# A selective scan in 32 steps a chunk: the carry added by TensorE, the exps four units ahead, the dt path first

## The diff under test

TensorE adds the first values to column 0 of `in_ps` itself, as a matmul of the identity with the carry product, in the same bank after the outer products; ScalarE's put goes, and with it the separate first outer product (`du0_d`, `du0_b`, `b_col` and their transfers). `decay` becomes a ring of 8, and the exps and A*dt run four units ahead instead of two. In each step A*dt stands ahead of the sums. `a_diag` is stored in half the columns, and an A*dt matmul reads 32 rows instead of 64. The rank-16 projection, dt and its splits move to earlier steps, B and C behind them; stores and reloads move with them. One activation table set is loaded by hand after the two Silus. The output tail moves to later steps.

```diff
-NDEC = 4
+NDEC = 8
+AHEAD = 4
+NFIRST = 4
...
# SyncE, front
-                if k == 20:  # du0_d store
-                if k == 22:  # dt_d store, then two du0_b loads
+                if k == 15:  # dt_d store
-                if k == 12:  # bp_d store
+                if k == 16:
-                if k == 14:  # b_lhs load
+                if k == 18:
-                if k == 25:  # up_d store, 8 transfers
+                if k == 19:
-                if k == 24:  # load_dt(r, 0)
+                if k == 22:
-                if k == 28:  # load_u(r, 0)
+                if k == 25:
-            step, k == 0:    # load_dt(r, 1)
+                if k == 28:
...
# TensorE
+            def add_carry(c, k):
+                pe.wait_ge(first_ready.sem, first_ready.at(c, k // 2))
+                for b in range(2):
+                    last = nc.tensor.matmul(in_ps[:, k % 2, b, :, 0], ident[:, :],
+                                            first_b[:, k // 2 % NFIRST, k % 2, b, :],
+                                            start=False, stop=True, skip_group_check=True)
                 last.then_inc(outer_ready.sem, 1)
...
-                        rows = slice(b * 64, (b + 1) * 64)
-                        last = nc.tensor.matmul(arg_ps[:, b, j, :], a_diag[rows, v * NJ + j, :],
+                        rows = slice(b * 64 + v // 8 * 32, b * 64 + (v // 8 + 1) * 32)
+                        last = nc.tensor.matmul(arg_ps[:, b, j, :], a_diag[rows, v % 8 * NJ + j, :],
                                                 dt_rhs[rows, s, (v % UG) * NJ + j, :], start=True, stop=True)
...
             def step(c, r, k, first, last):
                 outer(c, r, k)
+                add_carry(c, k)
+                arg(c, k + AHEAD)
                 if k >= 5:
                     add_states(c, k)
                 if k == 23:
                     pe.wait_ge(xpre_ready.sem, xpre_ready.all(c + 2))
                     turn_y(c, 0)
-                arg(c, k + 2)
...
# ScalarE
-            def put(c, k):
-                act.wait_ge(first_ready.sem, first_ready.at(c, k // 2))
-                act.wait_ge(outer_ready.sem, outer_ready.at(c, k))
-                nc.scalar.activation(in_ps[:, k % 2, :, :, 0], first_b[:, k // 2 % 2, k % 2, :, :],
-                                     ACT.Copy).then_inc(put_ready.sem, 1)
...
-                put(c, k)
...
-                if k in (0, 10) or (k == 4 and not first):
-                    pass
-                elif k in (1, 11):
-                    exps(c, k + 1)
-                    exps(c, k + 2)
-                else:
-                    exps(c, k + 2)
+                if k != 4 or first:
+                    exps(c, k + AHEAD)
...
                     nc.scalar.activation(z_raw[:, :, :], z_raw[:, :, :], ACT.Silu).then_inc(z_ready.sem, 1)
+                    nc.scalar.preload_act_table_set("natural_log_exp_and_others")
...
# VectorE
-                dve.wait_ge(put_ready.sem, put_ready.at(c, k))
+                dve.wait_ge(decay_ready.sem, decay_ready.at(c, k))
+                dve.wait_ge(outer_ready.sem, outer_ready.at(c, k))
...
# GpSimd
-                nc.gpsimd.tensor_tensor(to, at, of, ALU.mult).then_inc(kept.sem, 1)
-                ...
-                nc.gpsimd.tensor_tensor(to, to, of[:, v // UG, v % UG:v % UG + 2, :, :],
-                                        ALU.add).then_inc(first_ready.sem, 1)
+                nc.gpsimd.tensor_tensor(to, at, of, ALU.mult).then_inc(first_ready.sem, 1)
...
-                    first_values(c, r, k + 1, first and k + 1 < VU)
+                    first_values(c, k + 3, (first and k + 3 < VU) or (last and k + 3 >= STEPS))
```

More of the change, by code:

```diff
@@ L36 @@
 SC = 1.0 - SB * SB
-NDEC = 4
-NWEIGHTS = 18
+NDEC = 8
+AHEAD = 4
+NFIRST = 4
+NWEIGHTS = 17
 class Count:
@@ L79, in build @@
         up_d = nc.dram_tensor("up_d", (2, 2 * NP, T, DP * 2), bf16, kind="Internal").ap()
-        du0_d = nc.dram_tensor("du0_d", (2, NS, DI), fp32, kind="Internal").ap()
         w_in_sb = sb("w_in_sb", [P, NK, 2 * DI])
         w_c_sb = sb("w_c_sb", [P, ND, 2 * DS])
-        w_b_sb = sb("w_b_sb", [P, ND, 2 * DS])
+        w_b_sb = sb("w_b_sb", [P, ND, DS])
         w_r_sb = sb("w_r_sb", [P, ND, DTR])
@@ L195, in build @@
         cd_projected = count("cd_projected", 1)
+        r_projected = count("r_projected", 1)
+        r_copied = count("r_copied", 1)
         cd_copied = count("cd_copied", 1)
@@ L291, in _ @@
         def _(sp):
-            ahead(sp, [x_loaded, b_stored, b_loaded, dt_stored, *dt_loaded, u_stored, *u_loaded, du0_stored,
-                       du0_loaded, res_loaded, o_stored])
+            ahead(sp, [x_loaded, b_stored, b_loaded, dt_stored, *dt_loaded, u_stored, *u_loaded, res_loaded,
+                       o_stored])
             sp.wait_ge(zeroed, 1)
@@ L373, in front @@
             def front(c, r, k, opens):
-                if k == 12:
+                if k == 15:
+                    sp.wait_ge(dt_rests.sem, dt_rests.all(c))
+                    for part in range(3):
+                        for s in range(NS):
+                            sp.dma_start(dt_d[r, part, s].rearrange("(k p) t -> p k t", p=P),
+                                         dt_part[:, part, :, s * TS:(s + 1) * TS]).then_inc(dt_stored.sem, 16)
+                if k == 16:
                     sp.wait_ge(b_rests.sem, b_rests.all(c))
@@ L385, in front @@
                                      bp_d[r].rearrange("q t n s -> (q t) n s")).then_inc(b_loaded.sem, 16)
-                if k == 20:
-                    sp.wait_ge(du_copied.sem, du_copied.all(c))
-                    sp.dma_start(du0_d[r], du_t[0::TS, :, :].rearrange("p k d -> p (k d)")).then_inc(du0_stored.sem, 16)
-                if k == 22:
[L390 to L398, removed]
-                if k == 24:
+                if k == 19:
+                    sp.wait_ge(u_rests.sem, u_rests.all(c))
+                    for pair, (part, _) in enumerate(PAIRS):
+                        sp.dma_start(up_d[r, pair::NP].rearrange("e t d -> t e d"),
+                                     u_part[:, part, :, :].rearrange("p (e d) z -> p e (d z)", e=2)).then_inc(u_stored.sem, 16)
+                if k == 22:
                     sp.wait_ge(dt_stored.sem, dt_stored.all(c))
@@ L403, in front @@
                 if k == 25:
[L404 to L407, removed]
-                if k == 28:
                     read = now(sp, outer_ready.at(c - 1, 23))
@@ L412, in front, with step @@
                     load_u(r, 0)
-            def step(c, r, k, first, last):
-                if k == 0:
+                if k == 28:
                     sp.wait_ge(arg_ready.sem, arg_ready.all(c - 1))
                     load_dt(r, 1)
+            def step(c, r, k, first, last):
                 if k in (1, 9, 17):
@@ L422, in tail @@
             def tail(c, r, q, k, order, drained):
[L423 removed]
+                if k == 2:
                     sp.wait_ge(zeroed, 1)
@@ L445, in _ @@
             sp.wait_ge(u_loaded[0].sem, u_loaded[0].all(NSEQ * NQ))
-            sp.wait_ge(du0_stored.sem, du0_stored.all(NSEQ * NQ))
-            sp.wait_ge(du0_loaded.sem, du0_loaded.all(NSEQ * NQ))
+            sp.wait_ge(dt_loaded[1].sem, dt_loaded[1].all(NSEQ * NQ))
         @block.tensor
         def _(pe):
-            ahead(pe, [outer_ready, arg_ready, y_done, y_turned, xn_turned, x_projected, z_projected, cd_projected,
-                       dt_projected, du_turned, out_projected])
+            ahead(pe, [outer_ready, arg_ready, y_done, y_turned, xn_turned, x_projected, z_projected, r_projected,
+                       cd_projected, dt_projected, du_turned, out_projected])
             pe.wait_ge(weights_loaded, 16 * NWEIGHTS)
@@ L511, in prime @@
             def prime():
-                arg(0, 0)
-                arg(0, 1)
+                for k in range(AHEAD):
+                    arg(0, k)
             def step(c, r, k, first, last):
                 outer(c, r, k)
+                add_carry(c, k)
+                arg(c, k + AHEAD)
                 if k >= 5:
@@ L533, in early @@
             def early(c, q, k, order, begins, opens=False):
-                if k == 14:
+                if k == 15:
                     pe.wait_ge(xn_ready.sem, xn_ready.all(c))
-                    pe.wait_ge(relu_ready.sem, relu_ready.all(c - 1))
-                    if not opens:
-                        pe.wait_ge(o_copied.sem, o_copied.all(c - 3))
+                    pe.wait_ge(du_copied.sem, du_copied.all(c - 1))
                     for kk in range(NK):
@@ L544, in early @@
                     pe.wait_ge(xnT_ready.sem, xnT_ready.all(c))
-                    pe.wait_ge(du_copied.sem, du_copied.all(c - 1))
+                    if not opens:
+                        pe.wait_ge(o_copied.sem, o_copied.all(c - 3))
                     project(0, 0, x_projected)
@@ L563, in front @@
                     for d in range(ND):
```

(103 more changed lines are left out.)

111 lines of the change are left out of this document (38 added, 73 removed).

## What the kernel has to compute

```python
x1 = layernorm(x); xz = x1 @ W_in.T                       # 256 -> 2*512
xc, z = split(xz); xc = silu(causal_conv4(xc) + conv_b)   # 512 channels
dt, B, C = split(xc @ W_x.T, [16, 80])                    # rank 16, 64 states, 64 states
dt = softplus(dt @ W_dt.T + b_dt);  A = -exp(A_log)       # 512 x 64
for t in range(4096):                                     # the scan, per channel d and state s
    h = exp(dt[t, :, None] * A) * h + (dt[t] * xc[t])[:, None] * B[t, None, :]
    y[t] = (h * C[t]).sum(-1)
y = (y + xc * D) * silu(z)
out = x + layernorm(y @ W_out.T)                          # both orders added
```

## Baseline

| | before |
|---|---|
| median of three runs | 26464.33 us |
| profiled execution, its own time | 26484.97 us |
| its span | 26483.1 us |
| mean granted TensorE clock | 0.856 of full |
| PE busy | 18136.5 us (68%), 547472 matmuls |
| VectorE busy | 20065.8 us (76%) |
| ScalarE busy | 16335.6 us (62%) |
| GpSimd busy | 11714.8 us (44%) |
| chain that ended last | issue 26%, SPq 20%, PE 18%, POOL 16%, DMA 10%, DVE 7%, ACT 3% |

### Its profile

One profiled execution on the slowest core, in us unless ns is written; L12 is line 12 of the kernel. 1 busy time (PEld: TensorE's weight loads), 2 busy tenths in 40 slices (PEclk: granted clock), 3 DMA queues, 4 the chain that ended last, 5 costly groups with the idle time before them and its releaser, 6 DMA issues.

```text
span 26483.1 us, 1270070 instructions
## 1 busy us (share of the span) xinstructions
PE 18136.5 (68%) x547472; PEld 15283.6 (58%) x547472; DVE 20065.8 (76%) x9234; ACT 16335.6 (62%) x35378; POOL 11714.8 (44%) x19500
## 2 busy tenths in 40 slices
PE   5666666666666666666666666666666666666666
PEld 5555555555555555555555555555555555555555
DVE  6777777777777777777777777777777777777777
ACT  5666666666666666666666666666666666666666
POOL 3444444444444444444444444444444444444444
PEclk8888888888888888888888888888888888888888
DMA  2222222222222222222222222222222222222222
GB/s 67 65 70 66 71 67 70 68 66 70 66 70 66 70 67 68 69 66 72 65 70 67 66 70 66 72 66 70 66 70 67 67 70 66 70 66 68 69 66 70
DMA packets 3677289, 1803.75 MB, mean 68 GB/s; under 512 B 1864308, under 2 KB 3605364, under 8 KB 3671815
## 3 DMA queue, kind: packets, MB, share of 16 engines
q1 hardware_dynamic: 3671814, 1721.49, 23.3%
HBM read 1011.56 MB, written 708.84 MB: 65 GB/s over the span
## 4 chain that ended last, share of the span: by engine, by line
issue 26%; SPq 20%; PE 18%; POOL 16%; DMA 10%; DVE 7%; ACT 3%; POOLq 1%; ACTq 0%; DVEq 0%
DMA up_d<-u_part 7%; DVE h L835 6%; SPq L406 6%; PE y_ps L498 5%; PE in_ps L468 5%; SPq L356 4%; SPq L362 4%; PE arg_ps L484 3%; SPq L393 3%; DMA u_diag<-up_d 2%; POOL first_b L887 2%; ACT decay L645 2%; POOL gated L1024 2%; POOL series L972 2%; SPq L397 2%
## 5 line engine op out<-in xcount | busy, mean ns | idle before, releaser
L835 DVE TENSOR_TENSOR_SCAN h<-decay,in_ps 128x1024 f32<-128x1024 f32 x8192 | 19828.7, 2477 | 6227.3 <-PE y_ps L498 4696.6
L645 ACT ACTIVATE decay<-arg_ps 128x1008 f32<-128x1008 f32 x8194 | 9118.9, 1113 | 3218.3 <-PE arg_ps L484 3151.8
L468 PE MATMUL in_ps<-u_diag,b_lhs 128*128 128x64 bf16 x131072 | 5805.5, 202 | 5004.7 <-DMA u_diag<-up_d 2548.3
L468 PEld LDWEIGHTS in_ps<-u_diag,b_lhs 128*128 128x128 bf16 x131072 | 4994.4, 104 | 5939.0 <-issue 3571.2
L887 POOL TENSOR_TENSOR first_b<-first_a,carry 128x32 f32<-128x32 f32 x4032 | 1170.4, 290 | 13397.5 <-ACT first_a L646 13397.5
L498 PE MATMUL y_ps<-h,w_y 128*32 128x64 f32 x262144 | 6160.0, 241 | 132.9 <-ACT w_y L661 127.8
L484 PE MATMUL arg_ps<-dt_rhs,a_diag 64*128 64x64 bf16 x131104 | 3656.3, 200 | 2992.3 <-ACT first_a L646 2554.1
L638 ACT ACTIVATE in_ps<-first_b 128x16 f32<-128x16 f32 x8192 | 1625.5, 198 | 6410.3 <-PE in_ps L468 5021.5
L498 PEld LDWEIGHTS y_ps<-h,w_y 128*32 128x32 f32 x262144 | 4683.5, 119 | 620.8 <-ACT w_y L661 159.4
L484 PEld LDWEIGHTS arg_ps<-dt_rhs,a_diag 64*128 64x128 bf16 x131104 | 2625.2, 100 | 4032.4 <-ACT first_a L646 3004.0
L646 ACT ACTIVATE first_a<-arg_ps 128x16 f32<-128x16 f32 x8194 | 1606.6, 196 | 0.0
(11 more groups left out here) (100 smaller groups left out, 16246.6 us busy)
## 6 DMA issues: line engine op xcount, KB each, us to landing
up_d<-u_part SPq DMA_DIRECT2D x2056, 256.0 KB, 3.7
u_diag<-up_d SPq DMA_DIRECT2D x8200, 64.0 KB, 2.3
dt_rhs<-dt_d SPq DMA_DIRECT2D x4104, 64.0 KB
dt_d<-dt_part SPq DMA_DIRECT2D x1542, 64.0 KB, 2.1
b_lhs<-bp_d SPq DMA_DIRECT2D x514, 128.0 KB
du_b<-du_d SPq DMA_DIRECT2D x514, 128.0 KB
xt<-in_x SPq DMA_DIRECT2D x516, 64.0 KB, 3.6
bp_d<-b_part SPq DMA_DIRECT2D x2056, 16.0 KB, 1.8
```

The lines of the kernel that those rows point to most:

```text
L468: last = nc.tensor.matmul(in_ps[:, k % 2, b, :, n * TB:(n + 1) * TB].rearrange("p j (t z) -> p t j z", z=2), b_lhs[:, r, (k // VU) * TB + ...
L645: nc.scalar.activation(decay[:, k % NDEC, :, :, 1:TS], arg_ps[:, :, :, 1:TS], ACT.Exp)
L835: nc.vector.tensor_tensor_scan(h[:, g % 2, :, :, u].rearrange("p a t -> p (a t)"), decay[:, k % NDEC, :, :, :].rearrange("p b j t -> p (b ...
```

## Forecast, written ahead of the run

The bound was a loop between two in-order engines, VectorE's scans idling 6227.3 us. Gains of 9.5 + 4 + 6 - 2 = 17.5 us a chunk, times 256 = 4480 us, give about 21980 us; likeliest 21900, range 20900 to 23400.

## Timing with the edit

The edit cost 2.5% of the run time.

The changed kernel takes 27117.15 us (median of four runs, 27037.72 to 27251.11) against 26460.25 us before: a ratio of 1.0253, 95% interval 1.0212 to 1.0295. It is slower by 2.5%. The profiled execution has a span of 27249.3 us; the mean granted clock of TensorE went from 0.856 to 0.721.

A forecast was written before the change was run, and what follows sets the result against it.

The forecast's parts named there:

- TensorE's new load: Two fp32 products a step on TensorE, nearly as full as VectorE and two buffers apart: a loss of 2 us a chunk.
- Its price: fp32 128x128 group on TensorE: 1200.0/8256 = 0.145 us average, as a bound 2400 us on top of 18136 us busy.
- 10.57 us gap at the chunk's first step: VectorE idle from SyncE's late u store and the load behind it; earlier store removes about 9.5 us a chunk.
- The longer lead: Four units instead of two hide most of the 4.84 us gap from ScalarE's softplus burst delaying exps: about 4 us.
- the copy of ScalarE taken out of the loop: ScalarE's copy into the sums (198 ns plus two hand-offs) leaves the loop; small gaps shrink by about 6 us.
- The strongest way to the other side: Sums behind A*dt delay group starts, 1.5 us at eight a chunk; loads stay queue-bound: about 28000 us; slower chance 0.04.

## Looking back

### Why the prediction was wrong

The main cause of the slowdown is the carry's add as two fp32 products of the identity in each step. With them in bf16, and nothing else changed, the kernel took 23591.44 us instead of 27117.15; put alone into the kernel before, they took it from 26487.26 to 29690.21 us. They cost some 3200 to 3500 us, and the rest of the change gains 2896 us (26487.26 less 23591.44).

- The step that failed first: TensorE's new load was counted as 2 us a chunk, since it would hide under the scan. It measured 13.8 us (27117.15 less 23591.44, over 256 chunks). Its price was read wrongly: 1200.0 us over 8256 was taken for 0.145 us a product, but an fp32 product stands in these profiles as two records (32768 for the 16384 adds), and the 8256 records are 4128 products of 0.29 us. By that price, as an estimate, the adds come to some 4760 us, not 2400, and TensorE to 22900 with the 18136.5 that it had, above VectorE's 20066. In the trace an add took 0.26 us at the full clock and 0.386 on average.
- At the full clock the adds did hide, as forecast: at a granted clock of 1.00 scan follows scan. It was the clock that the forecast took as given. At 1.2 GHz a step of TensorE lasts 3.33 us with the adds and 2.52 us without, against a scan of 2.29 us, and with the adds the lower clock lasts longer: with two levels, a mean of 0.721 means the lower one for 2 x (1 - 0.721) = 56% of the time, against 29% before, 23% with the adds in bf16 and 12% with bf16 products of nearly the adds' length beside them. In that last kernel the extra products and the adds took 6014 us of TensorE, near the fp32 adds' 6316 us, and it needed 23981.74 us; with 8 columns in each extra product, 24185.86 us at a mean clock of 0.900. So neither the length of the adds nor their few columns alone kept the clock down. What is left is that these adds are fp32, but fp32 sums stand in every one of these kernels, also in those with a high clock. Why just these fp32 products go with the lower clock stays open.
- The Trainium skill, "TensorE: Matmul & The Clock Gate", section "What's actually happening", names two clocks, 1.2 and 2.4 GHz, and says that "the default state is throttled, and activity releases the throttle". The two levels agree with the rows (0.50 and 1.00). That busy TensorE is enough does not: it was busy for 10.00 us of 10 in three stretches in a row at 0.50. There the measurement decides. The Trainium skill's "FP8 and Floating Point Precision", section "TensorE Precision Notes", gives a true fp32 product four passes; the trace agrees in size, 0.52 us for the two fp32 adds against 0.13 us for the two in bf16 (13007.26 to 13007.39 in that kernel), at the full clock.
- Nearly all of the 10.57 us gap at the chunk's first step, 9.5 us, was to go with the earlier store of dt*u. The wait for dt*u did go (2548.3 to 22.6 us), and that gap shrank to 2.79 us in the chunk looked at. But the lead of four units wants the next chunk's dt two steps sooner than the lead of two did, and its reload now stands behind that store. So a gap of 7.45 us came up four steps before the chunk's end; with the adds in bf16 TensorE still waited 7.8 us for dt in each chunk. That is about what the rest of the change fell short by: 2896 us are 11.3 us a chunk, where 9.5, 4 and 6 us were forecast. With the reload moved ahead of the store and the fp32 adds kept, that wait was nearly gone, dt*u came late instead, and the kernel took 26105.56 us. The forecast followed one transfer and not the next one in the queue.
- The longer lead was to give 4 us (of the gap of 4.84 us, which stands at step 12 by the count of scans, not 11), and the copy of ScalarE taken out of the loop 6 us. Together that was about right, by an estimate: less TensorE's waits for the reload that was late in each, the scans' idle fell from 6227.3 - 2548.3 to 3580.1 - 2000.5 us with the adds in bf16, which is 8 us a chunk. They were not tried one by one.
- The strongest way to the other side was named as the sums behind A*dt holding up each group's first scan, with the load chain still bound by the queue, for 28000 us. Both are there: the scan after the 7.45 us is the first of a group, and its sums stand behind the A*dt that waited for dt. The profile's split hides it, since it names only the last to come: the sums ended 902.8 us of the scans' idle (4696.6 before), ScalarE's exps 3783.4. But it did not make the loss: in the same order, with the adds in bf16, the kernel took 23591.44 us. What the order costs by itself was not tried. So the time came near that forecast by another way.

### What to carry to other kernels

Before small fp32 products are put into a TensorE that is nearly full, price the step at both levels of its clock, count products and not records, and ask what the engine's mix of work does to the clock: here about the same TensorE time cost 390 us in bf16 and 3500 in fp32. When a unit is made to run further ahead, look for the inputs that are then wanted sooner, and where their transfers stand in the queue. When a wait has several releasers, look at what the instruction needs, and not only at the one that came last.

### What was not expected of the hardware

TensorE stayed at 1.2 GHz for over 40 us with a busy share of 10.00 in 10 us, while two fp32 adds with 8 columns were in each step; bf16 work of nearly their length left the mean clock at 0.940. The same fp32 adds also stand in the stretches at the full clock, so they do not bring the clock down each time. The scan itself, on another engine, took 2.29 us in stretches with TensorE at the lower clock and about 2.45 us (12.29 us for 5) at the full one; why was not tried.
